# Soft mixture stage of a decoder kernel: logits by slot from transposes in place of a second product

## Time and profile before

| what | value |
|---|---|
| median of three runs | 1484.06 us |
| time of the profiled execution | 1485.32 us |
| its span | 1483.5 us |
| mean granted TensorE clock | 0.911 |
| TensorE busy, 600 to 700 us | 98.12 us |
| ScalarE busy, 600 to 700 us | 73.78 us |
| VectorE busy, 600 to 700 us | 62.15 us |
| GpSimd busy, 600 to 700 us | 26.88 us |
| granted clock, 600 to 700 us | 1.00 |

### The profile page before, as it was taken

The page is one execution under the profiler, slowest core; times in us unless marked ns, Lnnn a source line. Parts: engine busy times, 40 slices in busy tenths (PEclk is TensorE's granted clock), DMA queues, the critical chain, the costliest instruction groups (busy, mean ns, idle before and its releaser), DMA issues. The chain is left out here.

```text
span 1483.5 us, 31005 instructions
## 1 busy us (share of the span) xinstructions
PE 1171.4 (79%) x10000; PEld 824.8 (56%) x10031; DVE 887.5 (60%) x2229; ACT 858.1 (58%) x1860; POOL 604.3 (41%) x816
## 2 busy tenths in 40 slices
PE   2777779998499999999997899983776768919845
PEld 1454456766355555555554566663666665619822
DVE  3677548887366666666663577774788635117612
ACT  3667446664377777777773656642777636207513
POOL 1444324443322222222221344433565525757753
PEclk9789979999699999999998899996999958959978
DMA  9900000000000000000000000000000000123342
GB/s 298 88 0 0 1 19 11 14 11 6 0 1 0 0 0 0 0 0 0 0 0 1 2 1 0 0 1 29 11 14 13 5 1 24 53 69 101 104 157 58
DMA packets 55537, 40.56 MB, mean 27 GB/s; under 512 B 14432, under 2 KB 50016, under 8 KB 55344
## 3 DMA queue, kind: packets, MB, share of 16 engines
q1 hardware_dynamic: 50096, 27.42, 8.8%
q0 software_dynamic: 4512, 9.32, 2.0%
q10 hardware_dynamic: 864, 3.02, 0.5%
HBM read 23.21 MB, written 16.53 MB: 27 GB/s over the span
## 5 line engine op out<-in xcount | busy, mean ns | idle before, releaser
L1163 ACT ACTIVATE sm_hidden<-sm_p_h 128x1024 f32<-128x1024 f32 x128 | 124.2, 1023 | 104.2 <-PE sm_p_h L1248 102.1
L1258 PE MATMUL sm_p_g<-sm_hidden,sm_combine_t 128*64 128x512 f32 x512 | 124.1, 606 | 0.8 <-ACT sm_hidden L1163 0.8
L904 DVE TENSOR_REDUCE at_neg_max<-at_p_s 128x16 f32<-128x1024 f32 x64 | 78.3, 1224 | 54.4 <-PE at_p_s L755 54.4
L2031 POOL DMA_INDIRECT results<-ex_y_out,ex_x_in x77 | 75.8, 985 | 32.0 <-issue 18.6
L684 POOL TENSOR_TENSOR at_centred<-at_tail_total,at_tail_moments 128x256 f32<-128x256 f32 x32 | 19.6, 612 | 167.9 <-DVE at_tail_moments L97 167.9
L1081 POOL TENSOR_TENSOR sm_rnorm<-sm_floor_ssq,minus_half 128x1 f32<-128x1 f32 x32 | 17.6, 548 | 161.1 <-DVE sm_floor_ssq L1325 161.1
L910 DVE TENSOR_TENSOR at_shifted<-at_p_s,at_neg_max 128x1024 f32<-128x1024 f32 x64 | 78.4, 1225 | 6.7
L669 POOL TENSOR_TENSOR at_spread_k<-at_k_t,pack 128x1024 f32<-128x1024 f32 x32 | 60.6, 1893 | 53.3 <-ACT at_k_t L844 53.3
L869 ACT ACTIVATE at_probs_t<-at_p_pt 128x512 f32<-128x512 f32 x128 | 69.6, 594 | 19.8 <-PE at_p_pt L766 19.1
L755 PE MATMUL at_p_s<-at_spread_k,at_spread_q 64*128 64x256 f32 x512 | 74.6, 411 | 0.0
L766 PE MATMUL at_p_pt<-pack,at_probs 128*128 128x128 f32 x512 | 71.6, 284 | 2.6 <-ACT at_probs L862 2.5
(11 more groups left out here) (333 smaller groups left out, 3467.5 us busy)
## 6 DMA issues: line engine op xcount, KB each, us to landing
ex_x_in<-sorted_rows SPq DMA_DIRECT2D x77, 65.0 KB, 1.9
sorted_rows<-zeros SPq DMA_DIRECT2D x1, 4966.5 KB, 41.0
ew<-w SPq DMA_DIRECT2D x1, 2048.0 KB, 13.2
at_c_in<-ctx SPq DMA_DIRECT2D x16, 128.0 KB, 2.1
cr_c_in<-ctx SPq DMA_DIRECT2D x16, 128.0 KB, 2.1
ex_rows<-results SPq DMA_DIRECT2D x4, 512.0 KB, 8.1
ex_rows<-results ACTq DMA_DIRECT2D x4, 512.0 KB, 8.6
out<-X SPq DMA_DIRECT2D x8, 256.0 KB, 2.3
```

The source lines that it names most:

```text
L904: nc.vector.tensor_reduce(neg_max[:, p, :], p_s[:, p, :, :, :, :].rearrange("p h b j k -> p (h b j) k"), AX_X, ALU.max, negate=True).then_ ...
L1163: nc.scalar.activation(hidden[:, c, :, :].rearrange("p b h -> p (b h)"), p_h[:, c % 2, :, :].rearrange("p b h -> p (b h)"), ACT.Gelu).then ...
L1258: last = pe.matmul(p_g[rows(b), :], combine_t[:, par, c, rows(b)], hidden[:, c, b, :], start=(c == 0), stop=(c == C - 1))
L2031: nc.gpsimd.indirect_dma_start(out=results, out_offset=bass.IndirectOffsetOnAxis(ap=x_in[:, s, D + 1:D + 2].bitcast(I32), axis=0), in_=y_o ...
```

```diff
+        logits_s = sb("logits_s", [P, SLOTS])
...
 # ScalarE
             def x_copy(t):
                 act.wait_ge(x_turned.sem, x_turned.now(t, 1))
                 act.wait_ge(x_split.sem, x_split.before(t, 1))
+                nc.scalar.activation(x_t[:, :], p_xt, ACT.Copy, scale=gain_x[:, :]).then_inc(x_ready.sem, 1)
+
+            def logits_copy(t):
                 act.wait_ge(logits_t_done.sem, logits_t_done.before(t, 1))
-                nc.scalar.activation(x_t[:, :], p_xt, ACT.Copy, scale=gain_x[:, :]).then_inc(x_ready.sem, 1)
+                act.wait_ge(logits_done.sem, logits_done.now(t, 1))
+                nc.scalar.activation(logits_s[:, :], p_l[:, :], ACT.Copy).then_inc(logits_copied.sem, 1)
...
                 if here(t + 2):
                     square(t + 2)
+                if here(t + 1):
+                    logits_copy(t + 1)
                 if here(t):
                     gelu(t, 0)
                     gelu(t, 1)
...
 # TensorE
             def logits_turned(t):
-                pe.wait_ge(x_ready.sem, x_ready.now(t, 1))
+                pe.wait_ge(logits_copied.sem, logits_copied.now(t, 1))
                 pe.wait_ge(dispatch_split.sem, dispatch_split.before(t, 1))
                 for c in range(C):
-                    last = pe.matmul(p_lt[:, c, :], slots_t[:, c * P:(c + 1) * P], x_t[:, :], start=True, stop=True)
+                    last = pe.transpose(p_lt[:, c, :], logits_s[:, c * P:(c + 1) * P], W["ident"])
                 last.then_inc(logits_t_done.sem, 1)
...
                 if here(t + 1):
-                    logits_turned(t + 1)
+                    logits(t + 1)
                 if here(t):
                     hidden_block(t, par, 0)
                     hidden_block(t, par, 1)
                 if here(t - 1):
                     turn_gathered(t - 1)
                 if here(t + 1):
-                    logits(t + 1)
+                    logits_turned(t + 1)
                 if here(t - 1):
                     times_w2(t - 1)
...
 # VectorE
             def max_over_slots(t):
                 dve.wait_ge(exped.sem, exped.before(t, 1))
-                dve.wait_ge(logits_done.sem, logits_done.now(t, 1))
-                nc.vector.tensor_reduce(neg_max[:, 0:1], p_l[:, :], AX_X, ALU.max, negate=True).then_inc(maxed.sem, 1)
+                dve.wait_ge(logits_copied.sem, logits_copied.now(t, 1))
+                nc.vector.tensor_reduce(neg_max[:, 0:1], logits_s[:, :], AX_X, ALU.max, negate=True).then_inc(maxed.sem, 1)
...
                 if here(t + 1):
-                    max_over_tokens(t + 1)
-                    subtract_max(t + 1)
+                    max_over_slots(t + 1)
                 if here(t - 1):
                     gathered_copy(t - 1)
                 if here(t + 1):
-                    max_over_slots(t + 1)
+                    max_over_tokens(t + 1)
+                    subtract_max(t + 1)
```

More of the change, by code:

```diff
@@ L1019, in stage_soft_mixture @@
         logits_t_done = sig("logits_t_done")
+        logits_copied = sig("logits_copied")
         maxed = sig("maxed")
@@ L1114, in _ @@
         def _(act):
-            credit(act, squared, x_ready, xw_ready, exped, exped_t, dispatch_ready, gelu_done)
+            credit(act, squared, x_ready, logits_copied, xw_ready, exped, exped_t, dispatch_ready, gelu_done)
             for c in range(C):
```

## The result

The changed kernel is slower, by some 2.2%: 1518.56 us (median of 4 runs, 1515.53 to 1520.55) against 1486.3 us for the kernel before in the same comparison; the ratio is 1.0223, 95% interval 1.02 to 1.0245. Its profiled execution took 1519.52 us, with a span of 1517.7 us, 34.2 us longer than before, at nearly the same mean granted clock (0.91 against 0.911).

The account below looks back on a forecast made before the run. The prediction took TensorE to bound the loop's turn: 0.53 + 0.1 - 0.25, about 0.35 us less, capped near 0.3, 8 us over 28 turns. With unrolled turns costing 1 us, 1484 - 8 + 1 = 1477 us, range 1471 to 1488.

Parts of the forecast that it names:

- TensorE is the limit, and the change takes half a microsecond from it: In the loop's turn: TensorE hardly waits; logits passes of 1.13 us go, four transposes come, about 0.5 us less work.
- the gap ahead of the second product: On TensorE, 1.50 us between gathered's transposes and the product with w2; shorter transposes leave some 0.25 us more empty.
- ScalarE's copy of 0.6 us: One added 128x512 copy on ScalarE, about 0.6 us, fits the roughly 3 us idle ahead of the first gelu.
- the shift ends about 5.4 us into the turn and the exp slips by only 0.1 us: VectorE's shift ends about 5.4 us instead of 2.65; ScalarE's exp slips 0.1 us if its load precedes the wait.
- the low part of x closes the turn with almost no slack: The low part of x ends 12.36 us into the turn, just when TensorE is free, capping the gain near 0.3 us.
- in the unrolled turns the load comes after the wait: In unrolled turns the exp slips about 1.3 us, costing some 0.5 us a turn, 1 to 2 us over three.
- The way to the slower side: In the loop too the exp's load waits for the shift: 0.9 us a turn more, 1509 us; slower had chance 0.14.
- The forecast of 0.3 us saved in a turn: In the loop, a net of about 0.35 us less per turn, capped near 0.3 us; 8 us over 28 turns.
- The rival explanation: ScalarE's added copy and TensorE's new order make the turn long whatever the load does; no chance given.

## Why the prediction failed

The main cause: the change makes VectorE finish the shifted logits (the logits by slot less their maximum over tokens) later, 5.3 us into the turn in place of 2.65 us, and the table load of the exp over tokens stands behind the wait for them, so its 1.28 us no longer runs in the shadow of VectorE's work. With nothing but two wait lines of ScalarE exchanged, so that the load no longer stands behind that wait, the changed kernel went from 1518.56 to 1479.87 us (two comparisons; the kernel before took 1486.3 and 1484.23 us in them), and its turn from 13.65 to 12.36 us.

- **That TensorE is the limit, and the change takes half a microsecond from it: right for the kernel before and for the work.** The eight passes of 1.13 us became four transposes of 0.60 us. The sum took 0.53 us off, which goes with 0.60 us; the row it quoted, 0.66 us, would have given 0.47. In the changed kernel TensorE was no longer the limit: it was busy 90.10 of 100 us, against 98.12 us before.
- **That the gap ahead of the second product eats some 0.25 us of it: right in kind and size.** TensorE's wait there rose from 0.15 us to 0.35 us in the changed kernel and to 0.41 us in the changed kernel with the two wait lines exchanged.
- **That ScalarE's copy of 0.6 us fits in its idle time: right.** It ran from 608.18 us for 0.60 us, and the gelu behind it still had 0.25 us to wait for TensorE.
- **That the shift ends about 5.4 us into the turn and the exp slips by only 0.1 us, "if the load runs ahead of the wait": this step failed.** The shift ended 5.3 us into the turn (612.40 - 607.12), as computed. But the load began only then, after ScalarE had idled 1.51 us, and the exp started 6.65 us into the turn, 1.3 us later than before. The evidence used for the loads was that of the gelu, which in the loop had run ahead of its wait. It could not be carried over: at the gelu in the loop a register instruction ahead of the load carries the wait that is long over, and the gelu itself the late one; at the exp the wait for the shift stands ahead of the load. The unrolled turns of the kernel before showed the same thing for the gelu, a load held back 1.50 us by TensorE, and this was read as a matter of unrolled turns alone. The loads of the exp gave no sign, since their shift had always been done long before.
- **That the low part of x closes the turn with almost no slack: right.** The changed kernel begins TensorE's turn with the product that needs the low part of x, made from the end of ScalarE's list. With the two wait lines exchanged that part ended some 0.1 us before TensorE took it up, with no wait at the head of the turn; with the lines as they were TensorE waited 0.93 and 1.09 us there. Of the exp's slip of 1.3 us all came through (13.65 against 12.36 us). In the kernel before with VectorE's shift made late in the same way, the same exchange moved the exp by 1.3 us too, and the turn by 0.70 us (13.32 against 12.62 us). There TensorE's turn begins with work that needs other things. That this order makes the difference is read from the traces; no run changed it alone.
- **That in the unrolled turns the load comes after the wait, for 1 to 2 us over three turns: right in kind, too small.** There the exp's load did come after the wait, as it did in the loop. The three intervals between loads that touch unrolled turns grew by 1.77, 0.99 and 0.37 us, 3.1 us together.
- **The way to the slower side was named, with this cause, and its price was too low:** 0.9 us a turn over 28 turns, 1509 us. It was 1.02 us over 30 turns, the unrolled ones included, which is 30.6 us in place of 25, and the start of the stage added 2.8 us. With a chance of 0.14 on slower, a step that rested on one analogy was trusted too much.
- **The forecast of 0.3 us saved in a turn, given the load: right.** With the two wait lines exchanged a turn inside the loop took 12.32 us, 0.31 us shorter than before. With the unrolled ones it was 12.36 us on average, 0.27 us shorter, and 30 such turns save 8.1 us.
- **A term that was left out: the start of the stage.** From the stage's first squares to the first exp load the kernel before took 27.5 us (375.9 to 403.4), the changed one 30.3 us (377.7 to 408.0), and the one with the wait lines exchanged 30.3 us too (378.9 to 409.2). There nothing overlaps yet. Before, the first tile's turned logits were a product that followed the copy of x directly; now three passes, ScalarE's copy of 0.60 us and then the transposes, 1.11 us at a granted clock of 0.50, stand one behind the other. From the start of the first tile's copy of x to the end of its shift it took 4.0 us before (386.22 to 390.25) and 6.7 us with the wait lines exchanged (389.19 to 395.84). So of the 8.1 us only some 5.3 are left, and that kernel gained 4.4 us in the medians, ratio 0.9966, and not 7.

The rival explanation, that the new copy and TensorE's new order cost the time whatever the load does, wanted a turn above 13.3 us with the wait lines exchanged, and 1484 to 1492 us for the kernel before with a late shift alone. The first gave 12.36 us, the second 1503.75 us, and 1484.68 us once the two wait lines were exchanged there too. TensorE's order may have a part in the size of the loss all the same, as the fifth point says.

The Trainium skill, "ScalarE: Activation LUTs", section "What ACT_TABLE_LOAD costs", gives 1283 ns for the load, and the traces agree, 1283 ns in all 31. It adds a drain of about 1380 ns, 2.66 us for a switch. Here the measurement decides: in the kernel before the gelu ahead of the load ends at 604.49 us, the load starts at 604.50 us and the exp behind it at 605.80 us, so the whole switch takes 1.31 us.

Left open: what the exchange of the two wait lines does to the kernel before with its early shift, which was not run (there ScalarE idled only 0.5 us in all ahead of the 31 loads); and why the stage itself began between 374.0 and 378.9 us in the five traces, though the stages ahead of it are unchanged. No run looked into it, and the differences of that size between single executions are not put down to any edit.

## What to carry to other kernels

In this kernel a table load stood directly ahead of the function that needed it, with one of that function's waits before it or with none: look in the instruction list which wait comes before the load, for each function and each unrolled copy, before its time is counted as hidden. If an input of that function will come later, let the wait before the load be the one that is over early (here by the order of two lines), or give the load something to run behind. And when work is put at the head of the turn of the busiest engine, check what it needs against the end of the other engines' lists: here a slip of 1.3 us was paid in full in one kernel and about half absorbed in the other.

## What the hardware showed beyond that

- A load held back cost its whole length. With ScalarE idle for 1.51 us ahead of it, the load still took 1283 ns and the exp followed at 1.29 us; the idle time gave nothing back.
- The same slip of ScalarE's exp, 1.3 us, was worth 1.29 us a turn in the changed kernel and 0.70 us in the kernel before with the late shift.
- A switch of function directly behind a running gelu took 1.31 us from the gelu's end to the exp's start, hardly more than the load's 1283 ns.
